# Row maxima of two PSUM banks taken in one vector operation instead of two

### What is the reference?

```python
x = L0_attn_x                                   # (4, 512, 256)
xn = _layernorm(x, axis=-1)
x = x + _L0_attn_ref(xn, ...) + _L0_ffn_ref(xn, ...)
# in _L0_attn_ref: 4 query groups, 8 heads, 8 elements a head
qh = q.reshape(b, s, N_QUERY, N_HEAD, D_HEAD)
kh = k.reshape(b, s, N_HEAD, D_HEAD)
scores = jnp.einsum('bsqhd,bthd->bqhst', qh, kh) * scale
probs = jax.nn.softmax(scores, axis=-1)
a_dot = jnp.einsum('bqhst,bthd->bsqhd', probs, vh)
```

### What was edited?

`maxima` reduces two banks in one `reduce_max` with two results per partition. `a_ready` is counted up once a unit, after the second of its matmuls, and `max_done` once a unit; all waits on the two are changed to match. The matmuls of both halves of a unit now wait once, ahead of the first half, until the unit that used the same banks has been reduced wholly: in the attention steps the unit `v - 2`, during the shared network the unit `v - 1`. During the shared network the order of the halves is 0, 1 instead of 1, 0.

```diff
@@ split_max (GpSimd)
-                pool.wait_ge(max_done, i * 16 + 16)
+                pool.wait_ge(max_done, i * 8 + 8)
@@ maxima (VectorE)
+                dve.wait_ge(a_ready, i * 8 + (v + 1))
                 if v == 0:
                     wait(dve, m_ready, i - 1)
-                for half in (1, 0):
-                    dve.wait_ge(a_ready, i * 16 + (2 * v + 2 - half))
-                    dve.reduce_max(smax[:, s % 2, 8 * half + v:8 * half + v + 1], ps[:, bank + half, :], X_AXIS)\
-                       .then_inc(max_done, 1)
+                dve.reduce_max(smax[:, s % 2, :].rearrange("p (half v) -> p half v", half=2)[:, :, v],
+                               ps[:, bank:bank + 2, :], X_AXIS).then_inc(max_done, 1)
@@ scores_for_max (TensorE, during the shared network)
-                for half in (1, 0):
-                    wait(pe, max_done, i * 16 + (2 * v - half))
-                    max_scores(s, v, half, bank).then_inc(a_ready, 1)
+                wait(pe, max_done, i * 8 + v)
+                for half in range(2):
+                    last = max_scores(s, v, half, bank)
+                last.then_inc(a_ready, 1)
@@ memory part (TensorE)
-                    pe.wait_ge(max_done, 32)
+                    pe.wait_ge(max_done, 16)
@@ step (TensorE, attention)
-                            if ahead:
-                                if v == 0 and half == 0:
+                            if ahead and half == 0:
+                                if v == 0:
                                     pe.wait_ge(stack_loaded[(s + 2) % 4], (blk + (s + 2) // 4) * 64 + 64)
-                                if isinstance(i, int) and i == 0 and v < 2 and half == 0:
+                                if isinstance(i, int) and i == 0 and v < 2:
                                     pe.wait_ge(mem_used, NT // 2 - 1 + v)
-                                wait(pe, max_done, (i + 2) * 16 + (2 * v + half - 3))
+                                wait(pe, max_done, (i + 2) * 8 + (v - 1))
                             pe.matmul(ps[:, RING[turn % 3], :], k_st[s][rows, P * t:P * (t + 1)],
                                       q_st[s][rows, g, :], start=True, stop=True).then_inc(scores_ready, 1)
                             if ahead:
-                                max_scores((s + 2) % 4, v, 1 - half, 2 * (v % 2)).then_inc(a_ready, 1)
+                                ins = max_scores((s + 2) % 4, v, 1 - half, 2 * (v % 2))
+                                if half == 1:
+                                    ins.then_inc(a_ready, 1)
```

### What does the profiler show before the change?

The page is one execution under the profiler, slowest core; times in us unless marked ns, Lnnn a source line. Parts: engine busy times, 40 slices in busy tenths (PEclk is TensorE's granted clock), DMA queues, the critical chain, the costliest instruction groups (busy, mean ns, idle before and its releaser), DMA issues.

```text
span 734.4 us, 16848 instructions
## 1 busy us (share of the span) xinstructions
PE 712.1 (97%) x5018; PEld 393.1 (54%) x5019; DVE 589.8 (80%) x1040; ACT 490.0 (67%) x886; POOL 137.7 (19%) x298
## 2 busy tenths in 40 slices
PE   8999999899999999999999999899999999999998
PEld 3455544632222222222222223588888888888887
DVE  6276489899999999999999992577777878766755
ACT  2473600299999999999999898756566665656322
POOL 1000000566642222111222211100000000005750
PEclk9999999999999999999999999999999999999999
DMA  9829200168521111001111362051111111122431
GB/s 304 286 71 325 66 1 0 34 204 258 171 64 33 33 34 34 26 25 33 33 33 33 97 223 84 15 172 43 57 50 50 50 50 57 43 101 80 137 109 42
DMA packets 50003, 65.42 MB, mean 89 GB/s; under 512 B 8216, under 2 KB 42928, under 8 KB 49968
## 3 DMA queue, kind: packets, MB, share of 16 engines
q1 hardware_dynamic: 37232, 39.92, 17.2%
q10 hardware_dynamic: 9664, 16.66, 6.9%
q0 software_dynamic: 3072, 8.39, 3.6%
HBM read 40.15 MB, written 24.38 MB: 88 GB/s over the span
## 4 chain that ended last, share of the span: by engine, by line
PE 71%; DVE 12%; issue 8%; ACT 7%; DVEq 1%; POOL 1%; ACTq 1%; POOLq 0%
PE ps L1432 14%; DVE smax L1026 10%; PE ps L1500 9%; PE ps L1401 9%; PE ps L1280 7%; PE ps L1456 7%; PE ps L1534 6%; ACT att L752 5%; PE ps L1272 4%; PE ps L1549 3%; PE ps L1304 3%; PE ps L1491 2%; PE ps L1238 2%; ACT o_sb L711 1%; PE ps L1386 1%
## 5 line engine op out<-in xcount | busy, mean ns | idle before, releaser
L1026 DVE TENSOR_REDUCE smax<-ps 128x1 f32<-128x512 f32 x512 | 309.3, 675 | 8.6 <-PE ps L1304 8.6
L752 ACT ACTIVATE att<-ps 128x512 f32<-128x512 f32 x512 | 273.5, 597 | 34.0 <-PE ps L1456 27.9
L1401 PE MATMUL ps<-att,v_head 128*32 128x256 f32 x2048 | 163.4, 391 | 6.3 <-ACT o_sb L711 5.8
L1456 PE MATMUL ps<-att 51*128 51x512 bf16 x512 | 159.8, 383 | 3.4 <-ACT att L752 1.1
L1304 PE MATMUL ps<-att 48*128 48x512 bf16 x512 | 159.0, 384 | 0.0
L1432 PE MATMUL ps<-att_r 128*128 128x512 f32 x456 | 117.6, 407 | 3.2 <-DVE att_r L1087 3.2
L1083 DVE TENSOR_TENSOR att_r<-big,att_r 128x1024 fp32r<-128x1024 f32 x76 | 89.8, 1222 | 24.7 <-ACT att_r L732 24.6
L1456 PEld LDWEIGHTS ps<-att 51*128 51x128 bf16 x512 | 38.3, 93 | 113.9 <-DVE smax L1026 64.5
L1432 PEld LDWEIGHTS ps<-att_r 128*128 128x128 f32 x456 | 85.6, 188 | 21.8 <-DVE att_r L1087 3.8
L1401 PEld LDWEIGHTS ps<-att,v_head 128*32 128x32 f32 x2048 | 40.6, 108 | 92.5 <-issue 49.3
L732 ACT ACTIVATE att_r<-big 128x1024 fp32r x74 | 74.3, 1052 | 19.4 <-issue 19.3
(11 more groups left out here) (167 smaller groups left out, 702.0 us busy)
## 6 DMA issues: line engine op xcount, KB each, us to landing
big<-w ACTq DMA_DIRECT2D x8, 1024.0 KB
q_stacks<-big SPq DMA_DIRECT2D x12, 512.0 KB
att<-q_stacks SPq DMA_DIRECT2D x64, 96.0 KB
slot_x<-zeros SPq DMA_DIRECT2D x1, 4992.0 KB, 17.9
e_x<-slot_x SPq DMA_DIRECT2D x39, 128.0 KB, 2.0
slot_y<-xn SPq DMA_DIRECT2D x39, 128.0 KB, 1.7
big<-w ACTq DMA_DIRECT2D x8, 512.0 KB
att<-k_stacks SPq DMA_DIRECT2D x64, 48.0 KB
```

The source lines that it names most:

```text
L752: act.activation(probs[:, t % 2, g, :], ps[:, RING[turn_of(u) % 3], :], ACT.Exp, scale=SCALE)\
L1026: dve.reduce_max(smax[:, s % 2, 8 * half + v:8 * half + v + 1], ps[:, bank + half, :], X_AXIS)\
L1401: last = pe.matmul(ps[32 * g:32 * (g + 1), 6, queries], v_head[:, s % 2, t, :], probs[:, t % 2, g, queries], start=s % 2 == 0 and t == 0 a ...
L1456: pe.matmul(ps[:, RING[turn % 3], :], k_st[s][rows, P * t:P * (t + 1)], q_st[s][rows, g, :], start=True, stop=True).then_inc(scores_ready, 1)
```

### How long did it take before?

| | |
|---|---|
| time, median of 3 runs | 738.71 us (737.17 to 740.52) |
| the profiled execution: its time, its span | 736.45 us, 734.4 us |
| TensorE (PE) busy | 712.1 us, 97% of the span |
| VectorE (DVE) busy | 589.8 us, 80% |
| ScalarE (ACT) busy | 490.0 us, 67% |
| share of the chain that ended last | PE 71%, DVE 12%, issue 8%, ACT 7% |
| reductions of 512 elements (`L1026`) | 512, 309.3 us busy |

### What was predicted before the run?

The prediction took VectorE to bound the attention, with TensorE close behind limiting the gain. It summed 738.7 - 4.5 (attention) + 1 (shared network) = 735.2 us, with a range of 728 to 744 us.

### What happened to the run time?

About level: a run takes 0.46% less time than it did.

The median fell from 738.19 to 735.47 us (6 runs each); the ratio is 0.9954, with a 95% interval of 0.9938 to 0.9971. The forecast was 735.2 us. In single executions TensorE runs at a granted clock of 0.50 in one or two places, for 3.41 or 6.83 us each; of the later executions of the kernel before, the 18 with a mean granted clock of 1.000 took 736.7 to 737.7 us, the six with 0.993 took 739.9 to 741.9 us. The profiled execution after (736.27 us) has two such stretches of 3.41 us, the one before (736.45 us) none, so the spans of the two profiles (734.4 us both) are not compared as a whole.

The account below looks back on a forecast made before the run.

Parts of the forecast that it names:

- VectorE sets the pace: Attention stage: VectorE, busy 39.55 of 40 us and idle only 2.8 of 240 us, was said to bound it.
- One operation over 1024 elements costs 538 ns more than one over 512: VectorE operations: 1222 ns against 684 ns, so 512 more elements in a reduction were put at about 538 ns.
- The pair itself: Attention reductions: one pair was to take 1.140 us instead of 1.203, 63 ns less, 12.3 us over 196 pairs if unbound.
- TensorE is next: Attention stage: TensorE, busy 39.12 of 40 us, limits shrinking to 2.2%, about 5 us of 240; 4.5 us gain counted.
- The single pair of banks during the shared network costs 1 us: Shared network, 16 pairs: with one pair of banks, reading and writing no longer overlap; 1 us lost.
- Two alternating pairs of banks hide the coarser hand-over in the attention: Attention stage: two pairs of banks alternate and should hide the waits for whole pairs; no loss counted.
- the rival: Late releases starve VectorE and ScalarE: 30 ns on each of 240 pairs, 7 us, giving 746 us; chance of slower 0.23.

### Why was the prediction right in its total and wrong in its steps?

The forecast was 735.2 us, the median 735.47 us; range and direction held. That the total came so close is luck: a gain forecast too large and a loss forecast too large made up for each other, and a part of the measured gain has no cause shown. The main cause was another than the one named. The attention gained because no register instruction (`ALU_OP` in the trace) stands any more between TensorE's wait for a free bank and the second half's score matmul: from the free bank to the load of its weights it was 0.113 us with it and 0.042 us without. When a wait that holds long before was added to the changed kernel in such a way that such an instruction came back, two steps of the attention went from 19.48 to 19.71 us; they had been 19.64 us before the change. A wait added so that its instruction ran ahead of the wait for the bank left them at 19.49 us. And in the kernel before, with only two waits swapped, a unit with such a stall was 0.09 us shorter wherever the matmul itself carried the wait for the bank, and not where another instruction did. In the two steps ahead of the program's loop, whose wait values are constants and where TensorE's only records at `L35` are bare waits, before and after, nothing was gained (19.51 us before, 19.61 after).

- **VectorE sets the pace, because it is busy 39.55 of 40 us and idles least.** This step failed. In the kernel before, with every reduction shortened to 488 of 512 keys and the hand-over by halves kept, VectorE had 0.6 us less to do in two steps, and they stayed at 19.64 us. The chain of waits had pointed the same wrong way, with 36% of a stretch on the reductions. The pace was TensorE's order of work, together with its stalls for ScalarE's exponentials. With only two waits on TensorE swapped and the reductions as they were, two steps fell to 19.55 us, though VectorE had idled only 2.8 us of 240 before. VectorE, with 39.55 of 40 us, was an engine whose work could be shortened for no gain.

- **One operation over 1024 elements costs 538 ns more than one over 512.** Right: 1215 - 675 = 540 ns. The pair itself was sized a little too low: 1.153 us from pair to pair, not 1.140, so 50 ns saved instead of 63.

- **TensorE is next, with 39.12 of 40 us; the stage can shrink by about 5 us, and 4.5 are counted.** This step failed too. TensorE did not come next but held the stage already, its busy share was no measure of what could be gained, and the term was too large: 29 steps took 1.74 us less. In two steps TensorE saves three times 0.08 us, at the three places where it stands for an exponential between two halves, and loses 0.07 us to a reduction that releases its banks late: 19.64 - 0.24 + 0.07 = 19.47, measured 19.48 us. With reductions over 384 of 512 keys, so that TensorE no longer stands for them, two steps take 19.41 us; in these steps a faster VectorE has no more than that to give.

- **The single pair of banks during the shared network costs 1 us.** Mis-sized: this part took 54.86 us instead of 54.79. TensorE does stand 0.35 us for the reduction at four places, but the matmuls of both halves then run together (0.39 us instead of 0.77 us with a wait between them), and a pair is reduced in 1.22 instead of 1.28 us. Here VectorE does count: with reductions over 384 of 512 keys this part took 53.27 us.

- **Two alternating pairs of banks hide the coarser hand-over in the attention; the rival: a late release starves the engines.** The hand-over is not hidden wholly: the term put at nothing is 0.07 us in two steps. The rival's mechanism is real. With the hand-over by pairs but still two reductions, two steps took 19.81 us and the kernel 740.63 us, 1.0007 to 1.0041 times before. The single reduction is what the coarser hand-over needs: 19.81 against 19.48 us.

So neither side of the change gained alone: less work for VectorE changed nothing under the hand-over by halves, the coarser hand-over with two reductions lost 0.17 us in two steps, and together they gained 0.16 us. Of the 2.7 us of the medians, 1.74 us is seen in the steps of the two profiles. The rest is not settled: parts with no changed instruction differed by -0.75 and -0.49 us, and two stretches at a granted clock of 0.50 in the profile after cost 1.45 and 1.63 us. The first of these parts differs as much without any cause in the program: where it ends, the first routing matmul stands at 78.17 us after the change, and at 79.15 us in the same kernel with a wait added in the attention alone.

### What carries over to other kernels?

Here three engines were busy for 39.12, 39.55 and 37.08 of 40 us, and the highest share did not name the one that set the pace; shorten each one's work a little, for a test, and see whether the steps get shorter. Try the wait that is fulfilled last on the matmul itself, with register instructions and waits that are fulfilled early ahead of it: here the weights were then loaded 0.042 us after the bank came free, and otherwise 0.104 or 0.113 us after. Look into the trace for where each wait went, as the same line of the kernel came out in two forms with the two waits swapped (120 and 72 units). A coarser hand-over and a merged operation should be tried together, since here neither gained without the other.

### What was not expected of the hardware?

A wait that is long fulfilled can cost time after a stall, by the place of its instruction: 0.08 us a place here. By the semaphore's updates in the traces, from 180 to 410 us, the shortest times from a free bank to the load of the second half's weights were 0.042 to 0.043 us where the matmul carries the wait for the bank (83 of 189 units in the kernel after), 0.112 to 0.114 us where a register instruction carries it (116 of 162 units in the kernel before), and 0.104 to 0.105 us where a bare wait instruction does (45 of 69 units with two waits swapped). The rest took longer. In the kernel before, where the matmul carries the wait, it was 0.041 to 0.043 us in 25 of 26 units. The reduction that the matmul waited for besides had been done at least 0.42 us before the bank was free, at each of the three places of every two steps, over the 24 steps of the loop. The second half follows the first by 0.29 us where its matmul carries the wait itself, and by 0.36 us behind a register instruction that carries it.

The granted clock fell in some executions and not in others, after the same idle time of TensorE. Busy time by engine and the granted clock (PEclk) from 146 to 150 and from 470 to 474 us, before and then after:

```profile
146.00:150.00 4.00, 3.90 (x39) 1.30 (x39) 4.00 (x7) 3.88 (x9) 3.16 (x5) 1.00 0.11 36
470.00:474.00 4.00, 4.00 (x21) 3.41 (x22) 3.74 (x5) 1.30 (x3) 2.96 (x3) 1.00 0.00 0
```

```profile
146.00:150.00 4.00, 4.00 (x33) 0.76 (x29) 2.80 (x4) 2.72 (x7) 3.23 (x4) 0.57 0.20 69
470.00:474.00 4.00, 4.00 (x15) 3.23 (x14) 2.65 (x3) 0.60 (x1) 3.11 (x3) 0.57 0.00 0
```

From 466 to 470 us TensorE was busy for 1.22 of 4 us in both profiles; from 470 us on the granted clock was 1.00 in one, and 0.50 for 3.41 us in the other. Ahead of 146 us, from 142 to 146, it was busy for 3.20 us before and 2.79 us after. With the wait put back by a register instruction TensorE was as little busy there, 2.79 us, and the granted clock stayed at 1.00. The low clock at 146 us came in two of five profiles with the hand-over by pairs and in none of three with that by halves; whether the change makes it likelier is open.
